# Context and eight square weights handed over transposed by the host, and loaded straight into the projection operands

**Profiler page.** The page is one execution under the profiler, slowest core; times in us unless marked ns, Lnnn a source line. Parts: engine busy times, 40 slices in busy tenths (PEclk is TensorE's granted clock), DMA queues, the critical chain, the costliest instruction groups (busy, mean ns, idle before and its releaser), DMA issues. The chain is left out here.

```text
span 944.3 us, 18212 instructions
## 1 busy us (share of the span) xinstructions
PE 686.2 (73%) x6284; PEld 488.0 (52%) x6285; DVE 541.8 (57%) x1384; ACT 381.7 (40%) x664; POOL 310.7 (33%) x407
## 2 busy tenths in 40 slices
PE   2699999937999999505777623888888864179980
PEld 2588777725777676403444312555556534047650
DVE  4777776526787864583333231788888746702113
ACT  2266556413555565202333301266665542023320
POOL 2323111022332210423767622222332001376772
PEclk9999999966999999556999965599999995569996
DMA  6800000000000000050111242000000000521115
GB/s 201 247 7 8 6 0 1 2 0 1 2 2 1 0 2 2 0 90 23 47 46 46 41 133 68 7 7 7 7 0 1 1 1 5 88 53 38 47 50 147
DMA packets 40339, 33.89 MB, mean 36 GB/s; under 512 B 4712, under 2 KB 34747, under 8 KB 40277
## 3 DMA queue, kind: packets, MB, share of 16 engines
q1 hardware_dynamic: 35156, 23.56, 9.9%
q0 software_dynamic: 5120, 9.50, 4.3%
HBM read 21.47 MB, written 12.62 MB: 36 GB/s over the span
## 5 line engine op out<-in xcount | busy, mean ns | idle before, releaser
L989 DVE TENSOR_REDUCE row_max<-W 128x4 f32<-128x512 f32 (+1 forms) x320 | 205.4, 684 | 74.0 <-PE W L1482 55.0
L767 ACT ACTIVATE PT<-ST 128x768 f32<-128x768 f32 (+1 forms) x192 | 161.9, 879 | 83.6 <-PE ST L1514 57.3
L1479 PE MATMUL W<-KS,QS 96*128 96x256 bf16 (+1 forms) x768 | 134.7, 270 | 24.3 <-DVE KS L981 8.3
L1479 PEld LDWEIGHTS W<-KS,QS 96*128 96x128 bf16 x768 | 73.1, 102 | 64.3 <-issue 15.7
L1510 PE MATMUL ST<-QS,KS 128*128 128x256 bf16 x384 | 101.7, 277 | 2.6 <-DVE QS L1008 2.1
L1533 PE MATMUL OT<-PT,VA 128*32 128x256 f32 (+1 forms) x1536 | 89.1, 350 | 1.0 <-ACT PT L767 1.0
L1482 PE MATMUL W<-const_b 128*128 128x128 bf16 x512 | 84.9, 227 | 0.0
L551 POOL TENSOR_TENSOR qk_s<-qk_s,qk_t 128x256 f32<-128x256 f32 (+1 forms) x16 | 15.9, 994 | 187.8 <-DVE qk_t L954 187.8
L1461 PE MATMUL W<-const_b,parts 128*96 128x128 bf16 x640 | 58.0, 239 | 12.9 <-POOL parts L571 9.0
L535 POOL TENSOR_TENSOR rstd<-var_eps,half_neg 128x2 f32<-128x2 f32 x24 | 16.9, 704 | 139.6 <-DVE var_eps L916 139.6
L757 ACT ACTIVATE KS<-W,hmask 96x1024 bf16<-96x1024 bf16 (+1 forms) x64 | 53.0, 891 | 20.5 <-PE W L1461 20.2
(11 more groups left out here) (247 smaller groups left out, 1410.1 us busy)
## 6 DMA issues: line engine op xcount, KB each, us to landing
token_rows<-rows SPq DMA_DIRECT2D x4, 1032.0 KB, 11.5
w_sb<-block_out SPq DMA_DIRECT2D x16, 256.0 KB, 4.2
ctx<-in_ctx SPq DMA_DIRECT2D x16, 128.0 KB, 2.2
w_sb<-in_L_ffn_w SPq DMA_DIRECT2D x2, 1024.0 KB, 7.1
cf_sb<-in_L_ffn_c_fc SPq DMA_DIRECT2D x1, 2048.0 KB, 15.2
block_out<-zero_row SPq DMA_DIRECT2D x1, 2048.0 KB, 9.1
out<-X SPq DMA_DIRECT2D x4, 256.0 KB, 2.9
const_f<-const_c SPq DMA_DIRECT2D x1, 672.5 KB, 8.1
```

What stands on the lines that cost most here:

```text
L767: act.activation(PT[p % 4][:, :, 0:L.cols], ST[p % 2][:, :, 0:L.cols], ACT.Exp, scale=L.scale).then_inc(s["exp"], 1)
L989: dve.tensor_reduce(row_max[:, i, h:h + k], bank[:, 0:k * t].rearrange("p (h t) -> p h t", t=t), AX.X, ALU.max).then_inc(s["w_dve"], 1)
L1479: last = pe.matmul(bank[:, j * t:(j + 1) * t], QS[m.par][0:MROW, h // L.per_group, i * P:(i + 1) * P], KS[m.par][0:MROW, h, 0:t], start=Tr ...
```

**Timings so far.**

| what | value |
|---|---|
| time, median of 3 executions | 945.11 us |
| the profiled execution's own time | 946.09 us |
| its span, first to last instruction | 944.3 us |
| TensorE matmul busy | 686.2 us (73%) |
| VectorE busy | 541.8 us (57%) |
| ScalarE busy | 381.7 us (40%) |
| GpSimd busy | 310.7 us (33%) |
| mean granted TensorE clock | 0.864 of full speed |
| turning the context (L1394, 32 matmuls) | 7.4 us busy |
| eviction of 512 columns to `xcT` (L706, 16 times) | mean 596 ns |
| eviction of 256 columns to `xcT` (L706, in `f0`, 8 times) | mean 383 ns |

**Task.**

```
for layer l in (0, 1):
    h = layernorm(x)
    q = h   @ Wq.T (+ bq)        # Wq, Wk, Wv, Wo: (128, 128), 16 heads of 8
    k = ctx @ Wk.T (+ bk)
    v = ctx @ Wv.T + bv
    x = x + softmax(q k^T / sqrt(8)) v @ Wo.T + bo    # l = 0 causal, l = 1 with rope
    x = x + feed_forward_l(x)    # l = 0: latent attention and 8 experts of 256;
                                 # l = 1: 8 experts of 512 with a capacity
```

**Patch.** The host passes the context as (8, 128, 256) and the eight weights as one array (128, 8, 128), both already transposed. The weights arrive by one DMA instead of eight, in the tile that the projections read. The context of a batch is loaded into the right half of `xcT`. TensorE's turnings of the context and the weights and their share of the evictions go. The wait for the context moves from the turning of the tokens to the projection of q and k, and the load of the batch two later now waits until v of this batch has been projected (before: until its context had been turned).

```diff
-            sp.dma_start(ctx_sb[par][:], ctx_in.rearrange("b (i p) d -> b p i d", p=P)[par]).then_inc(A[L.name][f"ctx{par}"], 16)
+            sp.dma_start(xcT[par][:, S:2 * S], ctx_in[par]).then_inc(A[L.name][f"ctx{par}"], 16)
...
-            for n, w in enumerate(w_square):
-                sp.dma_start(w_nat[:, n, :], w).then_inc(loaded["square"], 16)
+            sp.dma_start(w_T[:], w_square).then_inc(loaded["square"], 16)
...
-                        sp.wait_ge(A[LAYERS[0].name]["f_ready"], B * LAYERS[0].fills("f"))
+                        sp.wait_ge(A[LAYERS[0].name]["w_ready"], B * LAYERS[0].fills("w"))
...
-                            sp.wait_ge(s["f_ready"], Batch(r, par).of(L.fills("f"), L.filled("xT")))
-                            sp.dma_start(ctx_sb[par][:], fill[bass.ds(2 * r + (2 + par), 1)].rearrange(
-                                "b p i d -> p (b i) d")).then_inc(s[f"ctx{par}"], 16)
+                            sp.wait_ge(s["w_ready"], Batch(r, par).of(L.fills("w"), L.filled("v")))
+                            sp.dma_start(xcT[par][:, S:2 * S], ctx_in[bass.ds(2 * r + (2 + par), 1)].rearrange(
+                                "b d t -> d (b t)")).then_inc(s[f"ctx{par}"], 16)
...
-                n = 512 if L.ctx else S
-                act.activation(xcT[f.par][:, 0:n], item(f, "xT")[:, 0:n], ACT.Copy).then_inc(s["f_act"], 1)
+                act.activation(xcT[f.par][:, 0:S], item(f, "xT")[:, 0:S], ACT.Copy).then_inc(s["f_act"], 1)
...
-            act.wait_ge(wT_made, 2)
-            for n in range(2):
-                act.activation(w_T[:, 4 * n:4 * n + 4, :].rearrange("p n d -> p (n d)"), W[n][:], ACT.Copy)\
-                    .then_inc(wT_copied, 1)
...
-                if L.ctx:
-                    pe.wait_ge(s[f"ctx{f.par}"], f.half * 16 + 16)
-                    for i in range(TPB):
-                        last = pe.transpose(bank[:, S + i * P:S + (i + 1) * P], ctx_sb[f.par][:, i, :], ident_f)
...
+                if L.ctx:
+                    pe.wait_ge(s[f"ctx{f.par}"], f.half * 16 + 16)
                 if L.ctx and L.rope:
                     start_with_bias(bank, slice(2, 4))
...
-            pe.wait_ge(loaded["square"], 16 * 8)
-            for n in range(8):
-                last = pe.transpose(W[n // 4][:, (n % 4) * P:(n % 4 + 1) * P], w_nat[:, n, :], ident_f)
-                if n % 4 == 3:
-                    last.then_inc(wT_made, 1)
-            pe.wait_ge(wT_copied, 2)
+            pe.wait_ge(loaded["square"], 16)
```

More of the change, by code:

```diff
@@ L263, in program @@
         rope_t = sb("rope_t", [P, 48])
-        w_nat = rows[1][:, 0:8, 0:P]
         w_T = sb("w_T", [P, 8, P])
@@ L280, in program @@
         cp_sb = sb("cp_sb", [P, NE, 4, P])
-        ctx_sb = [sb(f"ctx{p}", [P, TPB, D]) for p in range(2)]
         xn = sb("xn", [P, TPB, D])
@@ L378, in program @@
         ksel_set = sem("ksel_set")
-        wT_made = sem("wT_made")
-        wT_copied = sem("wT_copied")
         N_SMALL = 14
@@ L414, in program @@
         loads_before = 16 * BLOCKS // RING
-        back_in = [(loaded["x"], 16), (loaded["consts"], 16), (loaded["square"], 16 * 8), (loaded["small"], 16 * N_SMALL)]
+        back_in = [(loaded["x"], 16), (loaded["consts"], 16), (loaded["square"], 16), (loaded["small"], 16 * N_SMALL)]
         block = stack.enter_context(nc.Block())
@@ L503, in _ @@
                     s = A[L.name]
-                    fill = ctx_in.rearrange("b (i p) d -> b p i d", p=P)
                     if n == 0:
@@ L1850 @@
     c, rope_tables, masks = constants()
-    arrays = {f"in_{n}": np.ascontiguousarray(a) for n, a in inputs.items()}
+    squares = [f"L{l}_xattn_W{m}" for l in (0, 1) for m in "qkvo"]
+    arrays = {f"in_{n}": np.ascontiguousarray(a) for n, a in inputs.items() if n not in squares}
+    arrays["in_ctx_1024"] = np.ascontiguousarray(np.asarray(inputs["ctx_1024"]).transpose(0, 2, 1))
+    arrays["square"] = np.ascontiguousarray(np.stack([np.asarray(inputs[n]).T for n in squares], 1))
     arrays.update(const_c=c, const_rope=rope_tables, const_masks=masks)
@@ L1858 @@
     block_out = nc.dram_tensor("block_out", (CHOICES * B * S, D), F32, kind="Internal").ap()
-    square = [g(f"L{l}_xattn_W{m}") for l in (0, 1) for m in "qkvo"]
+    square = ap["square"]
     biases = [g("L0_xattn_bv"), g("L0_xattn_bo")] + [g(f"L1_xattn_b{m}") for m in "qkvo"]
```

**Forecast.** The prediction took TensorE as a0's limit, TensorE and VectorE handing over in a1, and a chain behind the first projection; 3 + 2.4 + 2 + 1.4, about 9 us, gave 936.5 us, range 931 to 942.

**Effect.** Run time stayed within half a per cent, down by 0.28%.

The kernel after takes 941.56 us (median of 20 executions, 938.48 to 946.7) beside 944.52 us of the kernel before (20 executions in the same comparison). The ratio is 0.9972, with a 95% interval from 0.9961 to 0.9982: 3.0 us faster, by the interval 1.7 to 3.7 us.

What follows compares the result with a forecast made beforehand.

Steps and rivals of the forecast that it cites:

- In a0 TensorE is the limit: 24.75 of 25 us busy.: Steps of cross-attention a0: TensorE bounds them, so removing the context's turnings in six further batches saves about 2.4 us.
- Each pair of context turnings takes 0.38 us.: Cross-attention steps: at full clock each removed pair is worth 0.38 us, about 2.4 us for six further batches of a0.
- four fifths of the same saving: Steps of a1: TensorE and VectorE hand over to each other, busy 22.20 and 21.92 us; saving about 2 us.
- The opening, 3 us expected: Kernel's start: without the weights' turnings and evictions the first projection starts at about 14.3 instead of 17.25 us.
- What follows is a chain from this projection.: After the first projection: everything later depends on its start, so about 3 us come off the kernel's end.
- The opening of a1, 1.4 us expected: Start of a1: context still lands at 571.58 us, but the projection starts at once, not at 572.95 us; 1.4 us saved.
- I expect no new wait.: Later context loads: issued about half a step ahead, needing some 2 us, they delay nothing, except perhaps batch 2's.

**Why the gain was a third of the forecast.**

The main cause: the context's turnings stood in a wait. Of the 8.8 us forecast, 4.4 us were to come from the steps of the two cross-attentions, and these gave nothing. TensorE turns the tokens of the next batch at the boundary of a step, and right behind that it needs `m_tok`, which VectorE makes from the last row maxima. Without the two context turnings TensorE gets there 0.21 us earlier, at a boundary in a1, and waits 0.39 instead of 0.17 us. In all eight profiled kernels, with a second pair of turnings at that place or without, TensorE turns `m_tok` 0.98 or 0.99 us after the tokens in a0's steps, and 1.27 or 1.28 us after in a1's (four boundaries of each, behind the opening). Two experiments show that it is the place: with two turnings of the same size put back at the boundary, the kernel took 942.82 us (0.9976 of the kernel before; the changed kernel 0.9972), while with the same two in the middle of the step it took 946.91 us (1.0022), and a step of a0 grew from 19.37 to 19.59 us.

Point by point:

- "In a0 TensorE is the limit: 24.75 of 25 us busy." This step failed. TensorE has no room in the middle of a step, where added work costs its full length, but at the boundary it waits for VectorE, and the work was taken from the boundary. A busy share of 99% did not show this. The Trainium skill, Perfetto Trace Analysis, section Identifying the Most-Contended Engine, says that the matmul busy share is no good measure of how close a kernel is to its roofline, since matmuls are pipelined, and names the busy share of the weight loads as one to use instead. Here the weight loads filled 81% of the same 25 us (20.26 us before), less than the matmuls' 99%; where the room lay, only the wait at the boundary told.
- "Each pair of context turnings takes 0.38 us." Mis-sized as well: 0.38 us is the length of two overlapping records. From start to start a pair takes 0.22 us, and that is what the step grew by when a pair was put where it counts. (Six times 0.38 is also 2.28 and not 2.4 us.)
- For a1 the forecast took four fifths of the same saving. It failed in the same way: three steps took as long as before, to 0.11 us.
- The opening, 3 us expected: the first projection came 2.3 us earlier, and the second batch's 2.4 us, but only 1.0 us is left at the first update of `X`. The forecast had the first projection at 14.3 us, and it came at 14.95 us although the tokens were normalised 0.81 us earlier than counted on: ScalarE's table load (1.28 us, newly exposed) stood at nothing in the sum. That the constants landed 0.82 us earlier was luck as far as the forecast goes. The weights, expected to land when they did before (TensorE began on them at 12.27 us), landed at 10.61 us as one load, and nothing waited for them.
- "What follows is a chain from this projection." This failed too: VectorE's own work, the copies of `KS` and the splitting of the biases, ends at 27.44 us and holds the copy of `QS`. With ScalarE's table load moved to the start the kernel took 941.49 us, no less than the changed kernel beyond the noise: the first projection started 0.87 us earlier and the second batch's no earlier. Behind that, TensorE ran at 1.2 GHz in 38 to 40 us and again in 46 to 48 us, where before it did so only in the second stretch. With the waits there filled with small matmuls the clock stayed at full and the lead at the first update of `X` was 1.75 us; with the weights alone handed over transposed there was one such stretch (0.53 and 0.61 of full speed in 38 to 40 and 40 to 42 us), and the lead was 2.4 us. In the traces, then, the clock took part; that it is all of the loss is not shown, and with the waits filled the kernel took 943.55 us, no less than without.
- The opening of a1, 1.4 us expected: this was right. The projection waits for the context's transfer itself, and 1.42 us come off at the next batch's deviations (1.42 or 1.43 us in every kernel with the context handed over transposed); 0.48 us more come at the second batch, whose tokens and context were turned at 1.2 GHz with TensorE waited for. With the context alone handed over transposed, the kernel took 942.69 us (0.9975 of the time before); with the weights alone 944.91 us (0.9997), and no gain at this place.
- "I expect no new wait." Right: the context's load for the third batch is issued at 38.56 us and the projection that reads it starts at 45.6 us; such a load takes 2.0 us.

In the profiled executions 1.0 us in a0 and 1.9 us in a1's opening make 2.9 us, beside 3.0 us measured. This agreement is in part luck: in the stages between and behind, the profiled leads move by up to 1.9 us, forward or back (the kernel with turnings in the middle of the step left aside). In the changed kernel 1.2 us are gained between a0 and a1 and 1.1 us lost behind a1. With the weights alone a0 ran 2.4 us ahead in the trace, while the timed executions were 0.3 us faster, with an interval from 1.6 us faster to 1.0 us slower. What is settled is that the context half carries the gain and that the steps carry none of it; how much of the opening reaches the end stays open.

**What to carry to other kernels.**

Before counting the time of a removed instruction, look at what its engine does next: if the next instruction but one waits for another engine, the removed time turns into a longer wait there, however busy the engine is over the stretch. A cheap test is to put dummy work of the same size at that place and at another one; where it leaves the period as it is, the engine has room, and removing as much there cannot be expected to shorten the period. (What removing work from the middle of the step would give was not measured.) Where an operand comes by a late transfer, as at the opening of a stage, loading it in its final layout saves the whole path from the landing to the first use.

**What the hardware showed that was not expected.**

- ScalarE's table load took 1.28 us. It ran at 0.73 us, during the first transfers, where ScalarE's program opens with an activation of its own (the weights' evictions, or the tiny one put in), even when that activation started only at 14.24 us; it ran at 13.22 us, behind ScalarE's wait for TensorE, where the first activation is the eviction of the turned tokens. The Trainium skill, ScalarE: Activation LUTs, section What ACT_TABLE_LOAD costs, gives about 1283 ns for the load, which the trace agrees with, and about 1380 ns more for a drain at every switch to a different set; here the activation started 0.01 us after the load's end, so the load alone is what was seen.
- GpSimd's two subtractions of 256 columns took 1.61 us in the changed kernel, where only their first 0.05 us fell beside VectorE's copy of `KS`, and 2.79 us where their first 1.33 us did. The copy is not the whole of it: in the kernel before they took 2.28 us, all of it behind the copy and beside VectorE's splitting of the biases, and for the second batch, behind both, 1.29 us.
- With the weights alone handed over transposed, the mean granted clock over the whole span was 0.860 (10 executions) against 0.863 (31 executions of the kernel before): taking work out of TensorE's first microseconds did not raise it.
